# Order of loads, weight spreading and projections at the head of an attention and expert-lookup kernel

## The chip, the cores and the metric

The kernel runs on one Trainium2 chip, as one program on 8 NeuronCores; each core computes two of the sixteen batches and no core waits for another. The metric is device time in microseconds, of the slowest core. All times below are of the chip.

## What is computed

A gated cross-attention layer, then a gated expert lookup. Only the first part's beginning is touched by the change:

```python
x = x + tanh(g_xattn[0]) * attend(layernorm(x), ctx_2048, ...)     # per batch: T = 128 tokens, HID = 256
x = x + tanh(g_ffn[0]) * lookup(layernorm(x), ...)

# in attend: 32 query heads of width 8, 8 key heads, each used by 4 query heads
q = _heads(jnp.concatenate([ssm_states, hidden_states], axis=-1) @ Wq, H)
k = _heads(hidden_states @ Wk, HK)
v = _heads(hidden_states @ Wv, HK)
ssm_k = _heads(ssm_states @ Wsk, HK)
ssm_v = _heads(ssm_states @ Wsv, HK)
scores = jnp.einsum('bhqd,bhkd->bhqk', q, k) / np.sqrt(D) + bias   # over ssm keys, then own keys
scores = jnp.where(mask, scores, -jnp.inf)                         # windows of 64 and 32 tokens back
o = softmax(scores) @ vcat
return o @ Wo
```

`hidden_states` is the normalised x, `ssm_states` is ctx_2048. So queries and keys both have two sources: source 0 is ctx, which comes from memory already transposed, and source 1 is xn_t, the normalised x, which the kernel has to compute and transpose first.

## The kernel before

The program is written out by hand: each engine has its own list of steps in a fixed order, and semaphores link them. Nothing is scheduled by a compiler, so what stands first on an engine is also waited for first. All data of a core fit in SBUF, and every weight is loaded once. The two batches of the core follow each other through the stages, overlapped by the order of TensorE's list (lines 1039 to 1105); the change is only in what comes ahead of the first batch's scores.

*Loads.* SyncE and ScalarE each issue DMAs from their own queue. SyncE: x of batch 0, the small constants (identity, gates, head numbers), the half of wq for source 1, the rows of masks (max_rows), x of batch 1, then the constants and weights of later stages. ScalarE: ctx of batch 0, the half of wq for source 0, wk_in (the keys' weights of both sources), wv, ctx of batch 1.

*Norm of x.* DVE takes the statistics (L469 to L471), GpSimd the power (L330), DVE applies it (L474). TensorE transposes the result (`transpose_xn`, L777, with the identity out of the small constants), ScalarE copies it to SBUF as xn_t (`xn_copy`, L344).

*Keys' weights.* wk_in has 64 columns for each source and half of HID. `wk_spread` (L279) copies each head four times, into wk_sb, so that the keys' products give every key head once for each of its four query heads. Before, DVE does it for both sources, four copies of 128x256, behind the norm of batch 0.

*Projections.* `project_q(0)` computes two blocks c of 128 query columns: for source 0 both blocks, then for source 1 both blocks, two products (halves k of HID) for each, accumulated in a PSUM bank for each block. `project_k(0, c)` does the same for the keys, block by block with both sources. All use the helper `mm` (L713), so most rows of TensorE have line 713 and must be told apart by their operands: banks<-ctx_sb,wq_sb are queries from ctx, banks<-xn_t,wq_sb queries from xn_t, banks<-ctx_sb,wk_sb and banks<-xn_t,wk_sb keys. A float32 product has two records in the trace.

*After the projections.* DVE spreads each block of the queries over the heads (`q_spread`, L486, semaphore q_ready), ScalarE copies each block of keys (`k_copy`, L348, semaphore k_ready). Then TensorE computes scores for the maxima: `max_both` adds mask and ALiBi rows to four banks (`max_mask`, banks<-max_rows), then the windows (`max_window`, banks<-k_op,q_op). DVE takes the maxima (L493 to L495). Behind the scores of the first batch TensorE computes a product with less_base; in this document it serves as a mark in time.

*Ones.* `keep_warm(n)` (L768) issues n products of 512 columns with ones only, into a bank that nothing reads. Eight stand at the start of TensorE's list and four between the transposes and `project_q(0)`.

## Time and profile before

| | us |
|---|---|
| median of 3 runs | 98.55 |
| lowest, highest | 97.96, 99.22 |
| the profiled execution | 98.61 |
| its span on the slowest core (core 4) | 96.8 |
| span of the other cores | 94.2 to 96.7 |
| TensorE busy on core 4 | 90.4 (93%) |
| DVE, ScalarE, GpSimd busy | 62.9, 30.0, 6.2 |

The span is from a core's first to its last instruction; 1.8 us of the execution's own time lie outside it. In the profile PE is TensorE, PEld its weight loads, DVE is VectorE, ACT is ScalarE, POOL is GpSimd, SP is SyncE; ACTq and SPq are the issues of DMAs. L12 is line 12 of the kernel. A matmul's duration includes its way through the array, so the pace of a series is read from starts, not durations.

### The profile page before, as it was taken

What the parts mean: (1) busy time and instruction counts of PE and PEld (TensorE: products, weight loads), DVE (VectorE), ACT (ScalarE), POOL (GpSimd) and SP (SyncE); (2) the same over time, 40 slices, a digit from 0 to 9 for tenths busy, and PEclk for the clock granted to TensorE, in tenths of its full rate; (3) what the DMA queues carried; (4) which work ended last, traced back from release to release, by engine and by line L of the source; (5) the groups of instructions that cost most, each with busy time, mean ns of one, the idle gap of its engine ahead of it and who ended that gap; (6) DMA issues with size and microseconds to landing.
All of it is one profiled execution on the core that took longest, in us unless ns stands there. A gap on an engine that the chain in (4) does not pass through costs nothing.

```text
span 96.8 us, 2993 instructions; the slowest of 8 cores (94.2 to 96.8 us)
## 1 busy us (share of the span) xinstructions
PE 90.4 (93%) x1304; PEld 74.4 (77%) x1304; DVE 62.9 (65%) x213; ACT 30.0 (31%) x66; POOL 6.2 (6%) x14
## 2 busy tenths in 40 slices
PE   6749999999999999999999999999999999699990
PEld 2127977676787876976768999998999988598860
DVE  0223355993024559979999596796999999992001
ACT  0520030067942311371896654336124200000000
POOL 7720020000000020000000000300000000000000
PEclk9999999999999999999999999999999999999999
DMA  0999940000007998990000000000000000001001
GB/s 21 201 238 244 324 162 7 0 0 7 7 0 237 298 257 285 343 317 14 0 7 3 7 0 0 0 7 0 0 10 0 0 0 0 0 7 54 0 0 54
DMA packets 5037, 7.53 MB, mean 78 GB/s; under 512 B 480, under 2 KB 3904, under 8 KB 4768
## 3 DMA queue, kind: packets, MB, share of 16 engines
q1 hardware_dynamic: 4304, 6.55, 22.5%
q10 hardware_dynamic: 720, 0.79, 3.1%
q8 instruction: 10, 0.16, 0.7%
q14 instruction: 3, 0.02, 0.1%
HBM read 7.08 MB, written 0.26 MB: 76 GB/s over the span
## 4 chain that ended last, share of the span: by engine, by line
PE 72%; DVE 19%; DMA 3%; issue 1%; ACT 1%; POOL 1%; POOLq 0%
PE banks L713 39%; PE banks L1035 8%; PE banks L1004 8%; PE banks L969 4%; DMA x_in<-x 3%; DVE probs L285 3%; PE banks L1022 3%; DVE hots L628 2%; DVE top_i L555 2%; PE banks L985 2%; PE banks L950 2%; PE banks L768 2%; PE banks L933 2%; DVE top_s L546 2%; DVE hots L618 1%; DVE hs L646 1%
## 5 line engine op out<-in xcount | busy, mean ns | idle before, releaser
L1004 PE MATMUL banks<-xn_t,down_sb 128*128 128x128 f32 x128 | 15.5, 277 | 0.0
L1004 PEld LDWEIGHTS banks<-xn_t,down_sb 128*128 128x128 f32 x128 | 14.8, 192 | 0.2 <-issue 0.2
L1035 PE MATMUL banks<-up_sb,hs 128*128 128x256 f32 x64 | 14.2, 381 | 0.0
L1035 PEld LDWEIGHTS banks<-up_sb,hs 128*128 128x128 f32 x64 | 12.0, 190 | 1.5
L373 ACT ACTIVATE probs<-banks 128x512 f32<-128x512 f32 x16 | 8.4, 601 | 3.4 <-PE banks L713 3.4
L409 ACT ACTIVATE hs<-banks 128x512 f32<-128x512 f32 x8 | 4.8, 595 | 9.3 <-PE banks L1004 9.2
L713 PE MATMUL banks<-q_op,k_op 32*32 32x128 f32 (+1 forms) x224 | 7.4, 284 | 0.0
L495 DVE TENSOR_REDUCE m_neg<-banks 128x4 f32<-128x640 f32 x8 | 6.5, 813 | 0.0
L486 DVE TENSOR_TENSOR q_op<-banks,small 128x512 f32<-128x512 f32 x4 | 2.8, 691 | 5.7 <-PE banks L713 5.7
L713 PEld LDWEIGHTS banks<-k_op,q_op 32*128 32x128 f32 x128 | 5.1, 186 | 1.7 <-issue 1.7
L713 PE MATMUL banks<-k_op,q_op 32*128 32x160 f32 (+2 forms) x128 | 6.3, 295 | 0.0
L713 PEld LDWEIGHTS banks<-q_op,k_op 32*32 32x32 f32 (+1 forms) x224 | 5.4, 138 | 1.1 <-ACT probs L373 0.2
L768 PE MATMUL banks<-const-bfloat16-1.0 128*128 128x512 bf16 x12 | 5.5, 629 | 0.8 <-PEq L1204 0.8
L330 POOL TENSOR_TENSOR rstd<-var_eps,half_neg 128x1 f32<-128x1 f32 x4 | 2.6, 645 | 55.5 <-DVE var_eps L471 55.5
L646 DVE TENSOR_TENSOR hs<-banks,hs 128x512 f32<-128x512 f32 (+1 forms) x10 | 5.2, 572 | 0.2 <-PE banks L1022 0.2
L651 DVE SCALAR_TENSOR_TENSOR x_in<-banks,gates,x_in 128x256 f32<-128x256 f32 x2 | 1.0, 479 | 6.4 <-PE banks L1035 6.4
L713 PE MATMUL banks<-probs,v_near 128*32 128x128 f32 x128 | 5.1, 276 | 0.0
L628 DVE TENSOR_TENSOR hots<-iotas,ib 128x2048 bf16<-128x2048 bf16 x4 | 4.9, 1218 | 0.0
L469 DVE BATCH_NORM_STATS2 stats<-x_in 128x6 f32<-128x256 f32 x4 | 1.7, 424 | 4.2 <-DMA x_in<-x 4.1
L546 DVE MAX8 top_s<-sims 128x8 f32<-128x128 f32 x16 | 3.3, 278 | 1.6 <-ACT sims L403 1.6
L555 DVE FIND_INDEX8 top_i<-top_s,sims 128x8 uint32<-128x128 f32 x16 | 4.3, 281 | 0.0
L1022 PE MATMUL banks<-probs,hots 128*128 128x64 bf16 x96 | 3.2, 193 | 1.0 <-DVE probs L285 1.0
(104 smaller groups left out, 150.2 us busy)
## 6 DMA issues: line engine op xcount, KB each, us to landing
down_sb<-down_t SPq DMA_DIRECT2D x1, 2048.0 KB, 11.0
up_sb<-up SPq DMA_DIRECT2D x1, 2048.0 KB, 17.1
fwq_sb<-fwq SPq DMA_DIRECT2D x1, 512.0 KB, 6.7
ctx_sb<-ctx_t ACTq DMA_DIRECT2D x2, 128.0 KB, 5.8
x_in<-x SPq DMA_DIRECT2D x2, 128.0 KB, 5.6
wq_sb<-wq ACTq DMA_DIRECT2D x1, 256.0 KB, 5.2
wq_sb<-wq SPq DMA_DIRECT2D x1, 256.0 KB, 6.9
wo_sb<-wo SPq DMA_DIRECT2D x1, 256.0 KB, 6.0
```

The lines of the kernel that those rows point to most:

```text
L373: nc.scalar.activation(probs[:, kv, :], banks[:, near_bank[b][kv // 2] + kv % 2, :], ACT.Exp).then_inc(near_exp, 1)
L409: nc.scalar.activation(hs[b][:, 4 * c:4 * c + 4, :].rearrange("p a t -> p (a t)"), banks[:, 4 + c % 2, :], ACT.Silu).then_inc(hs_ready, 1)
L495: v.tensor_reduce(m_neg[b][:, kv, 2:4], src[:, :, MAX_AT[2]:MAX_AT[4]].rearrange("p g (n k) -> p g n k", n=2), AX_X, ALU.max, negate=True) ...
L546: best[half].append(mark(v.max(top_s[b][:, half, h], sims[b][:, half, h])))
L555: last = v.max_index(top_i[:, half, h], top_s[b][:, half, h], sims[b][:, half, h])
L628: v.tensor_tensor(hot2[b][:, qs], numbers(iota2, NK), paired(ib[:, 1, :], half, NK), ALU.is_equal)
L646: v.tensor_tensor(h, coef_ps[b][c].rearrange("p (g j a) -> p a j g", j=4, a=NI1)[:, first:end], h, ALU.mult).then_inc(act_ready, 1)
L713: return nc.tensor.matmul(out, lhs, rhs, start=start, stop=stop, skip_group_check=True)
L768: nc.tensor.matmul(to, one.broadcast_to([128, 128]), one.broadcast_to([128, 512]), start=True, stop=True)
L1004: last = nc.tensor.matmul(banks[:, 4 + c % 2, i * T:(i + 1) * T], down_sb[:, k, a * NK:(a + 1) * NK], xn2_t[b][:, k, :], start=(k == 0), s ...
L1022: last = nc.tensor.matmul(to[:, gi, :], hot2[b][:, gg // 2, :, gg % 2], w_hot1[b][:, part, gg // 2, :, gg % 2], start=(part == 0), stop=(p ...
L1035: last = nc.tensor.matmul(up_ps[b][:, 0:HID], hs[b][:, a, :], up_sb[:, a, :], start=(a == 0), stop=(a == NI1 - 1))
```

## The change

Five things, all in the head of the program. ScalarE issues wk_in first, then ctx and the low half of wq. The keys' weights of source 0 are spread by two copies of ScalarE ahead of its tanh, those of source 1 by DVE as before; each source has its own semaphore. TensorE computes keys of source 0 (both blocks), queries of source 0, keys of source 1, queries of source 1, in place of all queries and then all keys. The first mask product no longer waits for queries and keys: the masks of pair 1 wait for both blocks of queries, those of pair 2 for both blocks of keys, and the windows wait for their block of keys. The twelve products of ones stand all at the start.

```diff
--- before.py
+++ after.py
@@ -214,7 +214,7 @@
         pool_cleared = sem("pool_cleared")
         v_set = sem("v_set")
         gates_ready = sem("gates_ready")
-        wk_ready = sem("wk_ready")
+        wk_ready = [sem(f"wk_ready{a}") for a in range(NSRC)]
         var_ready = sem("var_ready")
         rstd_ready = sem("rstd_ready")
         xn_ready = sem("xn_ready")
@@ -277,7 +277,7 @@
             heads = wk_in[:, a, :, :].rearrange("p k (h d) -> p k h d", d=D)
             for k in range(KC):
                 last = copy(wk_sb[:, a, k], heads[:, k].unsqueeze(2).broadcast_to([128, NKV, NJ, D]))
-            last.then_inc(wk_ready, 1)
+            last.then_inc(wk_ready[a], 1)
 
         def weighed(engine, b, half, part):
 
@@ -409,11 +409,13 @@
                     nc.scalar.activation(hs[b][:, 4 * c:4 * c + 4, :].rearrange("p a t -> p (a t)"), banks[:, 4 + c % 2, :],
                                          ACT.Silu).then_inc(hs_ready, 1)
 
+            act.dma_start(wk_in[:, :, :, :], wk[:, :, :, :]).then_inc(wk_loaded, 16)
             act.dma_start(ctx_sb[0][:, :, :], ctx_t[0, :, :, :]).then_inc(ctx_loaded[0], 16)
             act.dma_start(wq_sb[:, 0:KC, :], wq[:, 0:KC, :]).then_inc(wq_loaded[0], 16)
-            act.dma_start(wk_in[:, :, :, :], wk[:, :, :, :]).then_inc(wk_loaded, 16)
             act.dma_start(wv_sb[:, :, :, :], wv[:, :, :, :]).then_inc(wv_loaded, 16)
             act.dma_start(ctx_sb[1][:, :, :], ctx_t[1, :, :, :]).then_inc(ctx_loaded[1], 16)
+            act.wait_ge(wk_loaded, 16)
+            wk_spread(nc.scalar.copy, 0)
             act.wait_ge(small_loaded, 16)
             nc.scalar.activation(gates[:, :], small[:, C_GATE:C_GATE + 2], ACT.Tanh).then_inc(gates_ready, 1)
             xn_copy(0)
@@ -654,7 +656,6 @@
             att_stats(0)
             att_norm(0)
             dve.wait_ge(wk_loaded, 16)
-            wk_spread(v.tensor_copy, 0)
             wk_spread(v.tensor_copy, 1)
             dve.wait_ge(small_loaded, 16)
             v.tensor_copy(bident[:, :], ident).then_inc(bident_ready, 1)
@@ -712,19 +713,17 @@
 
                 return nc.tensor.matmul(out, lhs, rhs, start=start, stop=stop, skip_group_check=True)
 
-            def project_q(b, cs=range(NC)):
+            def project_q(b, cs=range(NC), sources=range(NSRC)):
 
                 if b and 0 in cs:
                     pe.wait_ge(ctx_loaded[b], 16)
                     pe.wait_ge(v_ready, 1)
                     pe.wait_ge(xn_t_ready, b + 1)
-                for a in range(NSRC):
+                for a in sources:
                     if b == 0 and a == 0:
                         pe.wait_ge(wq_loaded[0], 16)
-                        pe.wait_ge(ctx_loaded[0], 16)
                     elif b == 0:
                         pe.wait_ge(wq_loaded[1], 16)
-                        pe.wait_ge(xn_t_ready, 1)
                     for c in cs:
                         for k in range(KC):
                             last = mm(q_ps[b][c], wq_sb[:, KC * a + k, 128 * c:128 * c + 128], src[a][b][:, k, :],
@@ -732,19 +731,24 @@
                         if a:
                             last.then_inc(q_projected, 1)
 
-            def project_k(b, c):
-
-                if b == 0 and c == 0:
-                    pe.wait_ge(wk_ready, NSRC)
-                elif b and c:
+            def project_k(b, c, sources=range(NSRC)):
+
+                if b and c:
                     pe.wait_ge(q_ready[1], 1)
-                for a in range(NSRC):
+                for a in sources:
+                    if b == 0 and c == 0:
+                        pe.wait_ge(wk_ready[a], 1)
+                        if a:
+                            pe.wait_ge(xn_t_ready, 1)
+                        else:
+                            pe.wait_ge(ctx_loaded[0], 16)
                     to = k_ps[b][c].rearrange("p (m a t) -> p a m t", a=NSRC, t=QB)[:, 1 - a]
                     for k in range(KC):
                         heads = wk_sb[:, a, k, NG4 * c:NG4 * c + NG4].rearrange("p h j d -> p (h j d)")
                         last = mm(to, heads, src[a][b][:, k, :],
                                   start=(a == 0 and k == 0), stop=(a == 1 and k == KC - 1))
-                last.then_inc(k_projected, 1)
+                    if a:
+                        last.then_inc(k_projected, 1)
 
             def project_v(b):
 
@@ -779,11 +783,14 @@
 
             def max_mask(b, p):
 
-                if p % 2 == 0:
-                    pe.wait_ge(q_ready[b], p // 2 + 1 if b else NC)
-                    pe.wait_ge(k_ready, NC * b + p // 2 + 1)
+                if b and p % 2 == 0:
+                    pe.wait_ge(q_ready[1], p // 2 + 1)
                 if (b, p) == (0, 0):
                     pe.wait_ge(max_rows_loaded, 2 * 16)
+                elif (b, p) == (0, 1):
+                    pe.wait_ge(q_ready[0], NC)
+                elif (b, p) == (0, 2):
+                    pe.wait_ge(k_ready, NC)
                 elif (b, p) == (1, 0):
                     pe.wait_ge(o_normed, NC)
                 elif (b, p) == (1, 1):
@@ -809,12 +816,14 @@
 
                 max_mask(b, 2 * c)
                 max_mask(b, 2 * c + 1)
+                pe.wait_ge(k_ready, NC * b + c + 1)
                 for n in range(NBLK):
                     max_window(b, 2 * c, n)
                     max_window(b, 2 * c + 1, n)
 
             def max_alone(b, p):
                 max_mask(b, p)
+                pe.wait_ge(k_ready, NC * b + p // 2 + 1)
                 for n in range(NBLK):
                     max_window(b, p, n)
 
@@ -1036,12 +1045,14 @@
                 if NI1 - 1 in groups:
                     last.then_inc(up_done, 1)
 
-            keep_warm(8)
+            keep_warm(12)
             transpose_xn(0)
-            keep_warm(4)
-            project_q(0)
-            project_k(0, 0)
-            project_k(0, 1)
+            project_k(0, 0, (0,))
+            project_k(0, 1, (0,))
+            project_q(0, sources=(0,))
+            project_k(0, 0, (1,))
+            project_k(0, 1, (1,))
+            project_q(0, sources=(1,))
             max_both(0, 0)
             max_both(0, 1)
             near_windows(0, 0)
```

TensorE at the start of its list, before:

```order
L768 MATMUL banks<-const-bfloat16-1.0 128x512 x8
L777 MATMUL banks<-small,xn 128x128 [waits xn_ready,small_loaded]
L777 MATMUL banks<-small,xn 128x128
L768 MATMUL banks<-const-bfloat16-1.0 128x512 x4
L713 MATMUL banks<-ctx_sb,wq_sb 128x128 [waits ctx_loaded0,wq_loaded0]
...
L713 MATMUL banks<-xn_t,wq_sb 128x128 [waits xn_t_ready,wq_loaded1]
...
L713 MATMUL banks<-ctx_sb,wk_sb 128x4x32 [waits wk_ready]
...
L713 MATMUL banks<-max_rows 128x512 [waits max_rows_loaded,k_ready,q_ready0]
```

and now:

```order
L772 MATMUL banks<-const-bfloat16-1.0 128x512 x12
L781 MATMUL banks<-small,xn 128x128 [waits xn_ready,small_loaded]
L781 MATMUL banks<-small,xn 128x128
L714 MATMUL banks<-ctx_sb,wk_sb 128x4x32 [waits ctx_loaded0,wk_ready0]
...
L714 MATMUL banks<-ctx_sb,wq_sb 128x128 [waits wq_loaded0]
...
L714 MATMUL banks<-xn_t,wk_sb 128x4x32 [waits xn_t_ready,wk_ready1]
...
L714 MATMUL banks<-xn_t,wq_sb 128x128 [waits wq_loaded1]
...
L714 MATMUL banks<-max_rows 128x512 [waits max_rows_loaded]
...
L714 MATMUL banks<-max_rows 128x512 [waits q_ready0]
...
L714 MATMUL banks<-k_op,q_op 128x64 [waits k_ready]
```

Four ones went to the front, the keys' products from ctx went ahead of the queries', the last four products ahead of the masks are queries from xn_t, and the one wait ahead of all masks has become three.

ScalarE at the start of its list, as a difference (- before, + now):

```order
-L412 DMA ctx_sb<-ctx_t 128x256
-L413 DMA wq_sb<-wq 128x512
-L414 DMA wk_in<-wk 128x256
+L412 DMA wk_in<-wk 128x256
+L413 DMA ctx_sb<-ctx_t 128x256
+L414 DMA wq_sb<-wq 128x512
 L415 DMA wv_sb<-wv 128x256
 L416 DMA ctx_sb<-ctx_t 128x256
-L418 ACT_TABLE_LOAD
-L418 ACTIVATE gates<-small 128x2
+L279 ACT_TABLE_LOAD
+L279 COPY wk_sb<-wk_in 128x256 x2
+L420 ACTIVATE gates<-small 128x2
```

wk_in moved from third to first, ctx and the low half of wq one place back, and two copies stand ahead of the tanh of the gates. On DVE two of the four copies into wk_sb are gone; the rest of its list is as it was.

## Rows read from the trace of the kernel before

**Rows 1.** Spans and granted clock of three of the eight cores

```profile
core 4: 96.8 us, clock 1.000
...
core 5: 95.6 us, clock 1.000
...
core 7: 94.2 us, clock 0.997
```

**Rows 2.** Chain of waits of core 4: start us, us, what

```profile
6.27 0.66 PE banks L777 x2
...
6.93 1.71 PE banks L768 x4
...
8.64 9.83 PE banks L713 x132
```

**Rows 3.** Timeline, the first less_base product on cores 4, 5 and 7

```profile
18.49 0.38 PE L713 MATMUL banks<-bident,less_base 128*128 128x512 bf16 x1
...
17.25 0.38 PE L713 MATMUL banks<-bident,less_base 128*128 128x512 bf16 x1
...
15.87 0.38 PE L713 MATMUL banks<-bident,less_base 128*128 128x512 bf16 x1
```

**Rows 4.** Timeline of core 4: start us, us, engine, line, operation, xcount

```profile
8.43 1.92 PE L713 MATMUL banks<-ctx_sb,wq_sb 128*128 128x128 f32 x8
...
10.13 1.92 PE L713 MATMUL banks<-xn_t,wq_sb 128*128 128x128 f32 x8
...
12.90 0.61 PE L713 MATMUL banks<-ctx_sb,wk_sb 128*128 128x128 f32 x4
...
13.35 0.61 PE L713 MATMUL banks<-xn_t,wk_sb 128*128 128x128 f32 x4
...
13.89 0.60 PE L713 MATMUL banks<-max_rows 35*128 35x512 bf16 x4
...
14.43 1.27 PE L713 MATMUL banks<-k_op,q_op 32*128 32x64 f32 x32
```

**Rows 5.** Timeline: core 4's copies, and core 1's table load and tanh

```profile
6.97 0.37 ACT L344 COPY xn_t<-banks 128x256 f32<-128x256 f32 x1 [1.47 <-PE banks L777]
...
8.83 0.90 DVE L279 COPY wk_sb<-wk_in 128x256 f32<-128x256 f32 x4 [2.71 <-DMA wk_in<-wk]
...
3.09 1.28 ACT L418 ACT_TABLE_LOAD   x1 [3.09 <-issue]
...
4.38 0.20 ACT L418 ACTIVATE gates<-small 128x2 f32<-128x2 f32 x1
```

**Rows 6.** Core 4: ctx's DMA, DMA issues to landing, sums from 8 to 12

```profile
L412 ACTq DMA_DIRECT2D ctx_sb<-ctx_t x1: 401/401/401, 0.7 to 0.7; - x1
DMA to landing us min/median/max: 3.7/3.7/3.7
...
wq_sb<-wq ACTq DMA_DIRECT2D x1, 256.0 KB, 5.2
wk_in<-wk ACTq DMA_DIRECT2D x1, 128.0 KB, 7.2
...
8.00:12.00 4.00, 4.00 (x19) 3.91 (x18) 1.72 (x6) 0.00 (x0) 0.00 (x0) 1.00 1.04 296
```

**Rows 7.** DMA issue of wk_in on core 5

```profile
wk_in<-wk ACTq DMA_DIRECT2D x1, 128.0 KB, 8.0
```

**Rows 8.** Timeline of core 2, two rows, and of core 3, one

```profile
9.63 1.06 PE L713 MATMUL banks<-xn_t,wq_sb 128*128 128x128 f32 x8
...
10.28 1.29 DVE L486 TENSOR_TENSOR q_op<-banks,small 128x512 f32<-128x512 f32 x2 [0.66 <-PE banks L713]
...
8.87 1.16 PE L713 MATMUL banks<-xn_t,wq_sb 128*128 128x128 f32 x8 [1.07 <-DMA wq_sb<-wq]
```

**Rows 9.** Timeline of core 0: transposes, then queries from ctx

```profile
7.26 0.44 PE L777 MATMUL banks<-small,xn 128*128 128x128 f32 x2 [2.92 <-DMA small<-small_in]
...
8.52 1.92 PE L713 MATMUL banks<-ctx_sb,wq_sb 128*128 128x128 f32 x8
```

## The prediction

> **What bounds the kernel now.** I read the views in this order. First the spans of the cores [rows 1]: the metric is the slowest of eight, and core 4 takes 96.8 us where core 7 takes 94.2. The program is the same on both, so I asked where the 2.6 us arise. The chain of waits of core 4 [rows 2] runs through the first load of x, the norm, two transposes, four products of ones and then TensorE without a gap up to the product with less_base. So the head of the program lies wholly on the path. The row of that less_base product on three cores [rows 3] settles the rest: it starts at 18.49, 17.25 and 15.87 us on cores 4, 5 and 7, and these cores end at 96.8, 95.6 and 94.2. The difference is 78.3 or 78.4 us on each. Behind this product the program takes the same time wherever the head ends, at least down to 15.87. Whatever the change gives or takes in the slowest core's head reaches the result one to one, and nothing else counts.
>
> In the head [rows 4] core 4 computes its four groups in this order: queries from ctx at 8.43, queries from xn_t at 10.13, keys, masks at 13.89, windows at 14.43. From the first window to less_base are 18.49 - 14.43 = 4.06 us, which I call the fixed stretch. A group of four products (the trace has two records for each, so x8) takes 1.70 us from start to start for the queries (10.13 - 8.43), and 2 x 0.45 = 0.90 us for the keys (13.35 - 12.90 is half a group). The granted clock is 1.00 all the time, but the pace shows that TensorE runs at its level of 1.2 GHz until the keys and at 2.4 GHz from there; the first eight products of ones, 3.57 us for 8 x 512 columns, are at the low level too.
>
> **The change part by part.**
>
> *Ones.* Four products are taken out between the transposes and the projections and put at the start. On core 4 the second stretch of them is 1.71 us on the path [rows 2]. Twelve at the low level take 12 x 3.57 / 8 = 5.36 us at most and run to 6.1; the transposes start at 6.27 because xn is ready only then, so the four cost nothing in their new place on this core. On a core with an earlier xn they can delay the transposes by up to half a microsecond, and that is covered by the wait for the load below; without that cover it would cost what it delays.
>
> *Keys' weights.* ScalarE gets two copies of 128x256, DVE loses two of four. The trace has no such copy on ScalarE from SBUF; the nearest row is xn_t, 0.37 us for the same shape [rows 5]. Two are 0.74, bounded by 0.4 below (DVE's four took 0.90, 0.22 each) and 1.5 above (twice the row). They start when the table is loaded, at 4.4, or when wk_in lands. It is now the first transfer on ScalarE's queue, where ctx landed 3.7 us after its issue, at 4.4 [rows 6]. So source 0 is spread by 5.2 (at most 6.0), ahead of the transposes' end at 6.9. DVE's half follows xn at 6.1 and is done by 6.6, before xn_t. tanh of the gates moves behind the copies and ends some 0.7 us later; xn_t, which stands behind it on ScalarE, waits for the transposes until 6.97 anyway. I cost all of it at nothing.
>
> The trace shows tanh starting at 4.38 on core 1, 0.01 us after the table load ends at 4.37 [rows 5]. The Trainium skill, page "ScalarE: Activation LUTs", section "What ACT_TABLE_LOAD costs", puts a drain of about 1.4 us behind each load. By that rule the spread would end at 6.6 instead of 5.2, which is still ahead of the transposes' end on core 4, and the sum would not change; the row shows no such drain.
>
> *The loads, and this is the term that decides.* On ScalarE's queue the order was ctx, wq (low half), wk_in and becomes wk_in, ctx, wq. The products keys-from-ctx need wk_in and ctx. The queries-from-ctx need the low half of wq, which moves from second place, with 256 KB and 5.2 us to landing (6.4), to third. The DMA engines are full (share 1.04 of sixteen engines between 8 and 12 us), and times to landing grow with the place in the queue: 3.7, 5.2 and 7.2 us for ScalarE's first three [rows 6]. Ahead of and with wk_in stood 128 + 256 + 128 KB on this queue, and 128 + 71 + 256 KB on SyncE's; ahead of and with wq stand the same 512 KB now and SyncE's are unchanged. So wq's low half should land when wk_in did: at 1.65 + 7.2 = 8.85 on core 4 and 9.65 on core 5 [rows 6, 7]. Bounds: 1.65 + 5.2 = 6.85 if it keeps its own time to landing, and 9.65 as the latest seen. I take 8.85 as typical and 9.15 to 9.65 as the slowest of eight.
>
> The Trainium skill, page "DMA: Bandwidth & Descriptors", section "Issuing engines are not separate DMA queues", says that transfers of the different issuing engines run on the same 16 DMA engines and interleave. By that rule a transfer's place in the total of bytes decides, and the sum is the one with 8.85; the growing times to landing agree.
>
> *The order of the products.* TensorE is through transposes and keys-from-ctx by 6.27 + 0.66 + 0.90 = 7.8 us at the high level, 8.6 at the low, so it then waits for wq. From the landing L on: queries-from-ctx 0.90, keys-from-xn_t 0.90, then queries-from-xn_t, at the high level. Behind these last the head now has a wait that was covered: on core 2 [rows 8] the queries-from-xn_t start at 9.63 and DVE's two spreads run from 10.28 for 1.29 us, to 11.57, which is 1.94 us after the start. Before, sixteen records of keys stood behind that, 1.8 us; now the masks of the second pair wait for both spreads, and all of TensorE stands behind them. Then two masks, 0.27 (half of 14.43 - 13.89), with 0.05 for the wake-up. The first window starts at L + 0.90 + 0.90 + 1.94 + 0.05 + 0.27 = L + 4.06. Both key copies of ScalarE (0.37 each) end within 0.8 us of the keys' end and are covered by the spreads. DVE's statistics of the second batch stand between spreads and maxima as before; the maxima need the filled windows, and the 1.27 us of the windows' row [rows 4] cover them.
>
> *The sum.* Core 4: 8.85 + 4.06 = 12.91 against 14.43, 1.5 us earlier. But core 5 comes to 9.65 + 4.06 = 13.71 (it was at 17.25 - 4.06 = 13.19). The early cores lose, the late ones gain; they all become as late as their load. The slowest of eight goes from 14.43 to between 13.2 (L = 9.15) and 13.7, on average 13.45, so 1.0 us is gained: 98.61 - 1.0 = 97.6 for the profiled execution, which stands 0.06 above the median of the runs. I predict 97.6 us, about 1% less. A measurement of this kernel can tell about 2% from no change, so this is within.
>
> **The rivals.**
>
> *The load is not late (A).* If wq's low half lands by 7.7, TensorE never waits: transposes at 6.27, three groups of 0.90 from 6.9, last queries at 9.6, window at 11.9. On core 0, where the small constants landed late and the transposes started at 7.26 [rows 9], it is 12.9. The slowest window between these, at 12.4, gives 98.61 - 14.43 + 12.4 = 96.6; at 11.9 it is 96.1. For it: this very transfer took 5.2 us to landing, on core 4, in second place. Against it: the queue's growing times to landing.
>
> *The clock is low behind the wait (B), the case on the slow side.* TensorE now stands idle between the ones and the transposes and again ahead of the queries-from-ctx. On core 0 it sat idle for 2.92 us, computed the transposes fast (0.44 us for two) and then the queries slowly again, 1.92 us for the eight records, at the low level [rows 9]. If the slowest core is low from L on, two groups cost 0.80 more each, the spreads are released 0.65 later, two masks cost 0.27 more: 2.5 us. With L = 8.95 the window is at 15.5, 1.1 later than now, 99.7 us; with L = 9.65, 100.4. It decides as soon as the slowest core's L is over 7.9 at the low level. Against it: on core 3 TensorE waited 1.07 us for wq and ran the next eight records in 1.16 us, at the high level [rows 8]; and the ones now run almost up to the transposes.
>
> The Trainium skill, page "TensorE: Matmul & The Clock Gate", states the same two levels and that idle gaps bring the low one back; it would make B's price the same 2.5 us, and core 0's rows agree that it occurs.
>
> *The change does not do what it says (C):* the exposed wait for the spreads and the later load eat all that the ones give, on a slowest core with L above 10.3: 98.6 or a little more. Only core 5's row points there.
>
> **How the numbers follow.** Forecast 0.70, A 0.17, B 0.08, C 0.05. The forecast's own spread is L from 8.8 to 9.9 on the slowest core, so 97.2 to 98.3; to hold eight in ten with part of A and B the range is 96.1 to 98.9. Faster by over 2% means below 96.6 us: half of A and a little of the forecast, with more room because the bounds of L reach so low, 0.18. Slower by over 2% is above 100.5: the end of B, 0.03. Within: 0.79.
>
> **What would show it.** In the profile of the changed kernel: an idle stretch on TensorE ahead of queries-from-ctx that ends with the DMA wq_sb<-wq of ScalarE's queue, at 8.5 to 9.7 us, on most cores; a time to landing of about 7 us for it; the last queries' eight records in about 1.1 us; then about 1 us idle ahead of a mask, released by DVE's q_op; first windows of all cores within 1.5 us of each other; less_base to the end unchanged at 78.3. It would be wrong if wq lands before 8, if queries or keys run at 1.70 for a group on the slowest core, if the ScalarE copies end after the transposes, or if the span behind less_base changes.

## The result and the profile after

The changed kernel took 99.61, 100.64 and 101.19 us against a median of 98.88 for the kernel before; the ratio is 1.020 (95% interval 1.012 to 1.028), so it is slower, and whether by more than 2% the interval leaves open. In a second measurement (e5) ten runs of it had a median of 99.39 us (97.58 to 99.91) against 98.49 for ten of before, 0.9% more; the ratio there is 1.003 (0.994 to 1.013) and by itself shows no difference. Runs of 108 to 111 us, in which two cores of a die have a clock of 0.83, occur with the kernel before, the changed kernel and e8, and stand in no number here; the ratios and their intervals also leave out each kernel's runs over 1.5% above its fastest, which drops 101.19 from the first ratio and all but the three shortest of the ten runs from the second, so that medians and single times are given too.

I had forecast 97.6 us. First the spans and granted clocks of all cores:

```profile
core 0: 94.3 us, clock 1.000
core 1: 96.1 us, clock 1.000
core 2: 97.6 us, clock 0.983
core 3: 97.8 us, clock 0.983
core 4: 97.9 us, clock 0.983
core 5: 95.1 us, clock 1.000
core 6: 94.4 us, clock 1.000
core 7: 99.4 us, clock 0.966
```

Four cores have a clock of 1.000 and take 94.3 to 96.1 us, which is what cores of the kernel before take. Four have 0.983 or 0.966 and take 97.6 to 99.4 us. The cores of before in [rows 1] have 1.000 and 0.997. A core at 0.98 is nothing new, though: before has one as well, its second slowest.

```profile
core 0: 96.7 us, clock 0.982
```

The chain of waits of core 7, the slowest (start us, us, what):

```profile
1.65 8.68 DMA wq_sb<-wq
...
10.37 5.50 PE banks L714 x24
...
15.90 0.70 DVE q_op L488
```

Before, the chain of the head went through x, the norm and the ones [rows 2]. Now it begins with the transfer of the low half of wq, which is issued at 1.65 us and needs 8.7. It was issued at 1.16 us and took 5.2 before [rows 6]. The timeline of core 7 in the head (the rows that answer to [rows 4] and [rows 5]):

```profile
0.77 5.10 PE L772 MATMUL banks<-const-bfloat16-1.0 128*128 128x512 bf16 x12 [0.77 <-PEq L1215]
...
3.09 1.28 ACT L279 ACT_TABLE_LOAD   x1 [3.09 <-issue]
...
4.38 0.71 ACT L279 COPY wk_sb<-wk_in 128x256 f32<-128x256 f32 x2
...
5.91 0.41 PE L781 MATMUL banks<-small,xn 128*128 128x128 f32 x2
...
6.16 1.06 PE L714 MATMUL banks<-ctx_sb,wk_sb 128*128 128x128 f32 x8
...
10.37 2.08 PE L714 MATMUL banks<-ctx_sb,wq_sb 128*128 128x128 f32 x8 [3.16 <-DMA wq_sb<-wq]
...
12.24 1.92 PE L714 MATMUL banks<-xn_t,wk_sb 128*128 128x128 f32 x8
...
13.95 1.91 PE L714 MATMUL banks<-xn_t,wq_sb 128*128 128x128 f32 x8
...
15.90 0.69 DVE L488 TENSOR_TENSOR q_op<-banks,small 128x512 f32<-128x512 f32 x1 [0.16 <-PE banks L714]
...
16.65 0.39 PE L714 MATMUL banks<-max_rows 35*128 35x512 bf16 x2 [0.47 <-DVE q_op L488]
...
16.97 1.27 PE L714 MATMUL banks<-k_op,q_op 32*128 32x64 f32 x32
```

The twelve ones, ScalarE's copies at 4.38 and the transposes at 5.91 are as forecast. Keys-from-ctx run at the high pace, 1.06 us for the eight records. Then TensorE waits 3.16 us for wq, and all three groups behind the wait run at the low pace: 1.87, 1.71 us from start to start where I had 0.90, and 1.91 for the records of the third where 1.06 is the high pace. The granted clock of the stretches of core 7 says the same (columns: us, busy time of TensorE, its weight loads, DVE, ScalarE and GpSimd, then granted clock, share of the DMA engines, GB/s):

```profile
9.00:10.00 1.00, 0.00 (x0) 0.00 (x0) 0.00 (x0) 0.00 (x0) 0.00 (x0) 0.50 0.94 278
...
9.00:12.20 3.20, 1.83 (x8) 1.83 (x9) 0.00 (x0) 0.00 (x0) 0.00 (x0) 0.50 0.99 293
...
17.00:99.40 82.40, 78.62 (x1256) 66.69 (x1254) 58.95 (x201) 27.45 (x61) 2.02 (x3) 1.00 0.18 56
```

The clock is 0.50 of full speed from 9 to 12.2 us, the level of 1.2 GHz, and 1.00 again behind the head. From 9 to 10 us TensorE does nothing and the clock is already 0.50: on this core it fell inside the idle stretch. From the first window (16.97) to the end are 82.4 us, as before (96.8 - 14.43). On the core with the earliest load the head ends early:

```profile
15.99 0.38 PE L714 MATMUL banks<-bident,less_base 128*128 128x512 bf16 x1
```

This is the row of [rows 3], on core 0, with a span of 94.3: again 78.3 us from less_base to the end; on cores 0 to 6 it is 78.3 to 78.6. So the whole loss is in the head, and the fixed stretch behind it held.

### The profile page after: what moved, and what is told of

It is laid out like the page before. It is cut to its first block, busy times and chain, and to the rows that moved or that the text cites. A ratio compares the mean times of both kernels' runs of the same rounds, so it can differ in the third digit from the quotient of the medians.

```text
span 99.4 us, 2990 instructions; the slowest of 8 cores (94.3 to 99.4 us)
## 1 busy us (share of the span) xinstructions
PE 91.2 (92%) x1304; PEld 74.9 (75%) x1304; DVE 62.4 (63%) x211; ACT 30.7 (31%) x68; POOL 6.2 (6%) x14
## 4 chain that ended last, share of the span: by engine, by line
PE 68%; DVE 18%; DMA 9%; ACT 1%; issue 1%; ACTq 1%
PE banks L714 38%; DMA wq_sb<-wq 9%; PE banks L1044 8%; PE banks L1013 7%; PE banks L978 4%; DVE probs L285 3%; PE banks L1031 3%; DVE hots L630 2%; DVE top_i L557 2%; PE banks L994 2%; PE banks L959 2%; PE banks L942 2%; DVE top_s L548 2%; DVE hots L620 1%; DVE hs L648 1%; PE banks L949 1%
## 5 line engine op out<-in xcount | busy, mean ns | idle before, releaser
L714 PE MATMUL banks<-ctx_sb,wq_sb 128*128 128x128 f32 x16 | 3.4, 364 | 3.2 <-DMA wq_sb<-wq 3.2
L714 PEld LDWEIGHTS banks<-ctx_sb,wq_sb 128*128 128x128 f32 x16 | 2.8, 259 | 3.5 <-DMA wq_sb<-wq 3.3
L772 PEld LDWEIGHTS banks<-const-bfloat16-1.0 128*128 128x128 bf16 x12 | 1.7, 144 | 3.5 <-issue 3.5
```

The lines of the kernel that those rows point to most:

```text
L714: return nc.tensor.matmul(out, lhs, rhs, start=start, stop=stop, skip_group_check=True)
L772: nc.tensor.matmul(to, one.broadcast_to([128, 128]), one.broadcast_to([128, 512]), start=True, stop=True)
```

## Experiments

In all of them the theories are these. Theory 1: TensorE's idle stretch ahead of the products that wait for a load lets its clock fall, and the slowest core is one on which this happened. Theory 2: the load itself comes too late, and the clock adds nothing.

**e1: ones in the gap.** Six more ones between keys-from-ctx and queries-from-ctx of the changed kernel.

```diff
             project_k(0, 1, (0,))
+            keep_warm(6)
             project_q(0, sources=(0,))
```

> The changed kernel with six more products of ones between keys-from-ctx and queries-from-ctx, where TensorE waits for wq (1.0 to 3.2 us in the profile of after). Theory 1 (the wait lets TensorE's clock fall, and the slowest core pays for it): with at most 2 us idle the clock stays at its high level on most cores, no core has a mean granted clock under 0.98 in its span, the first window starts 4.1 us behind the landing of wq, the slowest core is 97.5 to 98 us in span at a landing of 10.4 and the time falls by 1 to 2.5 us against the changed kernel, to 98.5. Theory 2 (the load alone: wq lands late and all stand behind it): the clock does not matter, time within 0.5 us of the changed kernel, 100 to 101.

Ten runs, 97.88 to 98.62 us, median 98.02, ratio to before 1.000 (0.996 to 1.003). No core had a granted clock under 0.996 in any run, and in none was the slowest core over 96.8 us. Timeline of core 1, the slowest in the profiled run:

```profile
6.79 1.47 PE L772 MATMUL banks<-const-bfloat16-1.0 128*128 128x512 bf16 x6
...
9.79 1.16 PE L714 MATMUL banks<-ctx_sb,wq_sb 128*128 128x128 f32 x8 [1.53 <-DMA wq_sb<-wq]
...
10.78 1.06 PE L714 MATMUL banks<-xn_t,wk_sb 128*128 128x128 f32 x8
...
11.68 1.06 PE L714 MATMUL banks<-xn_t,wq_sb 128*128 128x128 f32 x8
...
13.99 1.27 PE L714 MATMUL banks<-k_op,q_op 32*128 32x64 f32 x32
```

wq lands at 9.8 us here, later than on all but one core of the changed kernel's profile, TensorE still waits 1.53 us for it, and yet the first two groups take 0.99 and 0.90 from start to start and the third has the same 1.06 of the high pace. Products that compute nothing and that stand in idle time only take the loss away. Theory 2 alone is refuted. It does not become faster than before either: the first window is at 13.99, 4.20 us behind the landing of wq, because the load is late.

**e2 and e11: all keys' products first.**

```diff
             project_k(0, 0, (0,))
             project_k(0, 1, (0,))
-            project_q(0, sources=(0,))
             project_k(0, 0, (1,))
             project_k(0, 1, (1,))
+            project_q(0, sources=(0,))
             project_q(0, sources=(1,))
```

> The changed kernel with all keys' products (from ctx and from xn_t) ahead of all queries' products. Theory 1: keys-from-xn_t (0.9 us) fill part of the wait for wq and leave the path behind it, so the first window starts wq's landing + 3.2 instead of + 4.1, and fewer cores fall to the low clock (idle at most 2.3 instead of 3.2 us): 1 us less from the order and up to 2 from the clock, 97.5 to 99. Theory 2: 0.9 us less and no more, the clock as in after: 99.5 to 100.

97.04 to 97.19 us in four runs, ratio 0.991 (0.989 to 0.994): faster than before, by less than 2%, and below every run of the changed kernel. No fallen clock. Core 3, the slowest:

```profile
9.66 1.16 PE L714 MATMUL banks<-ctx_sb,wq_sb 128*128 128x128 f32 x8 [1.85 <-DMA wq_sb<-wq]
...
12.97 1.27 PE L714 MATMUL banks<-k_op,q_op 32*128 32x64 f32 x32
```

Keys-from-xn_t moved from behind the wait into it. The first window is 3.31 us behind the landing of wq, where the changed kernel has 4.2 at the high clock. The repeat on another chip:

> e2 once more on another chip, to rank it beside e9: no fallen clock, 97.1 us, 0.9% below before. If e2's four runs were lucky, cores with two and more microseconds of idle time ahead of the queries fall to 0.98 and such runs take 98 to 99.

Three runs of 96.79 to 97.20 us without a fallen clock, and one of 98.45 with one core at 0.982, which was the slowest. Median 97.12, ratio 0.983 (0.979 to 0.987) without that run. In the two profiled runs TensorE still idles for 1.4 to 1.9 us on the late cores and no core falls; the run with the fall has no trace, so its idle stretch is not known.

**e3: the ones alone.** The kernel before, with the twelve ones at the start.

```diff
-            keep_warm(8)
+            keep_warm(12)
             transpose_xn(0)
-            keep_warm(4)
             project_q(0)
```

> The kernel before with one part of the change: twelve products of ones at the start and none behind the transposes. Loads, spreading and order of the products as before. Theory 1: queries-from-ctx start at 7.4 instead of 8.4, wq's halves have landed at 6.4 and 8.5, keys wait for wk_in (8.9 on a typical core, 9.7 on the latest) and its spread (0.9): first window at 12 to 13.3 against 14.4, the time is 1 to 1.5 us below before, 97.0 to 97.5. If the ones behind the transposes were needed to keep the clock up, some cores fall to 0.98 and the time is 98.5 or more.

Ten runs, and they fall in two groups: four without a fallen clock, 96.68 to 97.14 us, and six with one or two cores at 0.982, 97.54 to 98.52, in which such a core is the slowest each time. The two sentences of the expectation describe these two groups, the first 0.3 us too high, the second by up to 1. Over all ten the median is 97.86, against 98.00 for sixteen runs of before, and the ratio, which rests on the five shortest, is 0.994 (0.989 to 0.999): by themselves the ones gain next to nothing. In the profiled run the row of core 4 shows it: queries-from-xn_t after an idle stretch at the low pace, 1.81 us for eight records.

```profile
9.17 1.81 PE L713 MATMUL banks<-xn_t,wq_sb 128*128 128x128 f32 x8 [1.63 <-DMA wq_sb<-wq]
```

**e7: e3 with ones in its gap.**

```diff
             transpose_xn(0)
-            project_q(0)
+            project_q(0, sources=(0,))
+            keep_warm(6)
+            project_q(0, sources=(1,))
```

> The kernel before with twelve ones at the start and six more where e3 stood idle, between the queries from ctx and those from xn_t (idle there 0.4 to 1.6 us in e3, and one core of eight fell to 0.98 in about half of its runs, 98.3 us, against 96.7 in the runs without). Theory 1: no core falls any more, all runs near 96.7 to 97.1, median 1.3% under before. If the fallen clock in e3 comes from something else than the idle stretch, the two groups of times stay and the median is 97.5 to 98.

96.75 to 97.40 us in four runs, none with a fallen clock; median 97.14, ratio 0.987 (0.979 to 0.994). On core 3, the slowest, the same queries now take 1.05 us:

```profile
8.54 1.47 PE L768 MATMUL banks<-const-bfloat16-1.0 128*128 128x512 bf16 x6
...
9.85 1.05 PE L713 MATMUL banks<-xn_t,wq_sb 128*128 128x128 f32 x8
```

**e4: the loads alone.** The kernel before with wk_in ahead of ctx and wq.

```diff
+            act.dma_start(wk_in[:, :, :, :], wk[:, :, :, :]).then_inc(wk_loaded, 16)
             act.dma_start(ctx_sb[0][:, :, :], ctx_t[0, :, :, :]).then_inc(ctx_loaded[0], 16)
             act.dma_start(wq_sb[:, 0:KC, :], wq[:, 0:KC, :]).then_inc(wq_loaded[0], 16)
-            act.dma_start(wk_in[:, :, :, :], wk[:, :, :, :]).then_inc(wk_loaded, 16)
```

> The kernel before with one part of the change: wk_in first on ScalarE's queue, then ctx and wq. Ones, spreading and order of the products as before (both sources of wk_in are still spread by DVE, which is early now). If the new order of loads is what makes wq late (8.5 to 10.4 as in after), queries-from-ctx start at 8.5 to 10.4 instead of 8.4, and the first window is at landing + 4.1 or later: 1 us slower than before with the clock high, over 2 us with it low, 99.5 to 101. If the load order does no harm, 98.5 to 99.

100.38 to 100.96 us, ratio 1.028 (1.024 to 1.033). This part of the change by itself costs as much as the whole change in the first measurement, and more than in the second. All queries and keys stand behind the late wq, and the four ones behind the transposes end long before it lands. Core 6, the slowest:

```profile
5.96 1.03 PE L768 MATMUL banks<-const-bfloat16-1.0 128*128 128x512 bf16 x4
...
9.74 2.08 PE L713 MATMUL banks<-ctx_sb,wq_sb 128*128 128x128 f32 x8 [2.74 <-DMA wq_sb<-wq]
...
11.61 1.91 PE L713 MATMUL banks<-xn_t,wq_sb 128*128 128x128 f32 x8
```

The idle stretch is 2.74 us, the ones before it run at the high pace (1.03 us for four), the queries behind it at the low. A fall is not needed for the loss: in two of the four runs the slowest core has a clock of 1.000 (99.2 and 99.0 us), and in the profiled run the four cores at 1.000 compute queries-from-ctx at the low pace, three of them for the whole group, behind four ones at the low pace. Those three had not risen yet, and end at 97.4 to 97.7 us.

**e6: the change without its order of loads.** The changed kernel with ScalarE's loads in the order of before; spreading and ones stay as changed.

```diff
-            act.dma_start(wk_in[:, :, :, :], wk[:, :, :, :]).then_inc(wk_loaded, 16)
             act.dma_start(ctx_sb[0][:, :, :], ctx_t[0, :, :, :]).then_inc(ctx_loaded[0], 16)
             act.dma_start(wq_sb[:, 0:KC, :], wq[:, 0:KC, :]).then_inc(wq_loaded[0], 16)
+            act.dma_start(wk_in[:, :, :, :], wk[:, :, :, :]).then_inc(wk_loaded, 16)
```

> The changed kernel with one part undone: ScalarE issues ctx, wq, wk_in in the order of before. Order of products, spreading and ones as in the change. Now keys-from-ctx stand first on TensorE and wait for wk_in (8.4 to 9.7) and its copy on ScalarE (0.7): idle from 6.3 to 9.2 or later, longer than in the changed kernel, and all four groups stand behind it. Theory 1: the clock falls on most cores; with the clock high the first window is at landing + 0.7 + 0.9 + 4.1 = 14.6, with it low 3.3 later; time 101 to 103. Theory 2 (what hurts is the load order alone): 98.5 to 99.5, as wk_in's old place is then the good one.

101.58 to 102.24 us, ratio 1.035 (1.027 to 1.043), and all eight cores have a fallen clock in every run. Keys-from-ctx wait for wk_in and its copies, 4.26 us on core 0, and three groups follow at the low pace:

```profile
10.36 2.08 PE L714 MATMUL banks<-ctx_sb,wk_sb 128*128 128x128 f32 x8 [4.26 <-ACT wk_sb L279]
...
12.23 1.92 PE L714 MATMUL banks<-ctx_sb,wq_sb 128*128 128x128 f32 x8
```

The new order of the products needs the new order of loads. The order of loads alone (e4) and the rest without it (e6) both lose; with both, less is lost than in e6 beside it (101.88 against 99.39, medians).

**e5: the changed kernel again.**

> The changed kernel once more, beside the others on one chip. Theory 1 (the wait for wq lets the clock fall): in every run some cores have a mean granted clock of 0.98 or less and these are the slowest, 97.5 to 99.5 in span, while cores at 1.00 stay within 94 to 96.5; time 99.6 to 101, about 2 to 3% over before. If the first runs were an accident of one chip: 98 to 99 and most runs without a fallen clock.

Nine of ten runs have one to three cores at 0.98, and one of these is the slowest each time: 98.99 to 99.91 us. The tenth run has none, and takes 97.58. The mechanism is as expected; the size was not, the medians differ by 0.9% and not by 2 to 3%. The two profiled runs suggest why: wq landed at 8.2 to 9.4 us here and at up to 10.4 in the first, and no core here has the 0.966 of the first run's core 7. Two cores of this run:

```profile
core 1: 96.0 us, clock 1.000
...
core 6: 97.6 us, clock 0.983
```

Both have the same load time within 0.03 us (wq at 9.41 and 9.44) and nearly the same idle stretch (2.10 and 2.01 us). Core 6 fell and lost 1.6 us against core 1. Its clock came back in the second group behind the wait:

```profile
9.44 2.08 PE L714 MATMUL banks<-ctx_sb,wq_sb 128*128 128x128 f32 x8 [2.01 <-DMA wq_sb<-wq]
...
15.20 1.27 PE L714 MATMUL banks<-k_op,q_op 32*128 32x64 f32 x32
```

From landing to first window it needs 5.76 us. Core 1 is the one on which the groups run as I had worked out:

```profile
9.41 1.16 PE L714 MATMUL banks<-ctx_sb,wq_sb 128*128 128x128 f32 x8 [2.10 <-DMA wq_sb<-wq]
...
11.30 1.06 PE L714 MATMUL banks<-xn_t,wq_sb 128*128 128x128 f32 x8
11.95 1.29 DVE L488 TENSOR_TENSOR q_op<-banks,small 128x512 f32<-128x512 f32 x2 [5.54 <-PE banks L714]
...
13.61 1.27 PE L714 MATMUL banks<-k_op,q_op 32*128 32x64 f32 x32
```

From the landing at 9.41 to the first window at 13.61 are 4.20 us.

**e8: e2 with three ones and the queries by blocks.**

```diff
             project_k(0, 1, (1,))
-            project_q(0, sources=(0,))
-            project_q(0, sources=(1,))
+            keep_warm(3)
+            project_q(0, (0,))
+            project_q(0, (1,))
```

> e2 (all keys' products first, 97.1 us) with three ones behind the keys' products, and the queries computed block by block, so that DVE's first spread starts behind one block's two sources. The idle stretch ahead of the queries shrinks by up to 0.6 us; no core falls. The spreads end 2.7 us behind the landing of wq instead of 2.85, the first window 0.15 us earlier: 96.9, range 96.5 to 97.3, the best of all. If the block order does nothing, 97.1 as e2; if the three ones delay the cores whose wq lands early, this changes no slowest core.

96.75, 96.89 and 97.70 us in three runs, none with a fallen clock; ratio 0.989 (0.977 to 1.000). The times can't tell 0.15 us, but the trace can. Core 1, the slowest:

```profile
9.45 0.71 PE L714 MATMUL banks<-ctx_sb,wq_sb 128*128 128x128 f32 x4 [1.04 <-DMA wq_sb<-wq]
...
12.60 1.27 PE L714 MATMUL banks<-k_op,q_op 32*128 32x64 f32 x32
```

From landing to first window are 3.15 us where e2 has 3.31: the order by blocks gives what was expected.

**e9: e7 with the spread on two engines.** DVE copies the weights of source 0, ScalarE those of source 1 behind xn_t; each source has its own semaphore again (the diff shows the copies only).

```diff
+            act.wait_ge(wk_loaded, 16)
+            wk_spread(nc.scalar.copy, 1)
             k_copy(0, 0)
...
-            wk_spread(v.tensor_copy, 1)
```

> e7 (order of loads and products of before, twelve ones at the start, six between the two sources of the queries) with the keys' weights spread by both engines: DVE source 0 (0.49 us for two copies), ScalarE source 1 behind its copy of xn_t (0.71). In e7 four copies of DVE take 0.90 behind the landing of wk_in and the keys wait for them on the cores that end last. Theory: keys start up to 0.4 us earlier there, first window of the slowest core at 12.8 instead of 13.2, no fallen clock, 96.8 us against 97.1. If the path of the slowest core goes through the queries' load and not through the spread, nothing changes: 97.1.

Two runs without a fallen clock, 96.92 and 97.20 us, and two with one core fallen, 98.97 and 99.56. The first two are no different from e7 (96.75 to 97.40), the other branch of the expectation; on e7's slowest core, too, the keys follow the queries without a wait for the spread. The other two say that my "no fallen clock" was wrong. Core 0 of the profiled run:

```profile
7.51 1.91 PE L714 MATMUL banks<-ctx_sb,wq_sb 128*128 128x128 f32 x8 [0.58 <-DMA wq_sb<-wq]
...
8.68 0.71 ACT L279 COPY wk_sb<-wk_in 128x256 f32<-128x256 f32 x2 [1.34 <-DMA wk_in<-wk]
...
9.21 2.41 PE L769 MATMUL banks<-const-bfloat16-1.0 128*128 128x512 bf16 x6
...
11.46 1.05 PE L714 MATMUL banks<-xn_t,wq_sb 128*128 128x128 f32 x8
...
12.35 0.61 PE L714 MATMUL banks<-ctx_sb,wk_sb 128*128 128x128 f32 x4
```

The copies at 8.68 (ScalarE's, the slower ones) are done long before the keys at 12.35. The granted clock falls to 0.50 at 7.7 us, just after queries-from-ctx began at 7.51, behind an idle stretch of 1.23 us ahead of the transposes (the small constants came late) and one of 0.58 ahead of wq. So it fell ahead of the ones that were to keep it up, and the six ones then cost 2.25 us instead of 1.31 in e7. Filling products are a gain at the high level and a cost at the low one.

**e10: four ones at the start.** e2 with `keep_warm(4)` in place of `keep_warm(12)`.

> e2 (keys' products first, twelve ones, 97.1 us) with four ones at the start instead of twelve. TensorE then works until 2.9 us and rests until the transposes at 5.6 to 6.3. Theory 1 (what TensorE did before the projections sets its level there): the groups run at the low pace, 1.70 us instead of 0.90 for each, two of them ahead of the landing of wq and two behind it; the first window is 1.5 to 2.5 us later, time 98.6 to 99.6. Rival (the twelve ones do nothing, only the idle stretch ahead of the queries counts): 97.1 as e2.

97.48 to 98.89 us, median 98.21 against 97.12 for e11 beside it, ratio to before 0.995 (0.989 to 1.000). Core 2, the slowest:

```profile
6.31 1.92 PE L714 MATMUL banks<-ctx_sb,wk_sb 128*128 128x128 f32 x8
...
8.02 1.92 PE L714 MATMUL banks<-xn_t,wk_sb 128*128 128x128 f32 x8
...
9.73 1.40 PE L714 MATMUL banks<-ctx_sb,wq_sb 128*128 128x128 f32 x8
```

Both keys' groups take 1.71 us from start to start, so the ones at the start do set the level of what follows. The median lies 0.4 us below my range of 98.6 to 99.6; in the profiled run the clock has risen when the queries' groups begin, or rises during the first.

**e12: e2 with six ones.**

```diff
             project_k(0, 1, (1,))
+            keep_warm(6)
             project_q(0, sources=(0,))
```

> e2 and e11 (all keys' products first; one of their eight runs had a core at 0.98 and took 98.4) with six ones between the keys' and the queries' products, 1.3 us at the high level, which ends at 8.9 to 9.5 us: about when wq lands on the slowest cores. Theory 1: no run has a fallen clock, all between 96.8 and 97.5, median 97.1 to 97.2, 1 to 1.5% below before. If the idle stretch ahead of the queries is not what lowers the clock, about one run in eight still takes 98.4.

Twelve runs, 96.96 to 97.61 us, median 97.23, no fallen clock in any; ratio 0.992 (0.988 to 0.995). In the profiled run the ones end at 8.9 to 9.8 us, and on seven of eight cores the queries follow them without a wait for wq; whether fewer would do was not tried.

The runs together ("fallen" is a mean granted clock from 0.96 to 0.985 on at least one core):

| kernel | runs | with a fallen core, us | without, us |
|---|---|---|---|
| before, beside e1 to e12 | 48 | 34: 97.39 to 99.74 | 14: 97.07 to 99.28 |
| changed, both measurements | 13 | 12: 98.99 to 101.19 | 1: 97.58 |
| changed, gap filled (e1) | 10 | 0 | 97.88 to 98.62 |
| keys first (e2, e11) | 8 | 1: 98.45 | 7: 96.79 to 97.20 |
| keys first, gap filled (e12) | 12 | 0 | 96.96 to 97.61 |
| keys first, three ones in the gap, queries by blocks (e8) | 3 | 0 | 96.75 to 97.70 |
| keys first, four ones at the start (e10) | 4 | 0 | 97.48 to 98.89 |
| ones only (e3) | 10 | 6: 97.54 to 98.52 | 4: 96.68 to 97.14 |
| ones, gap filled (e7) | 4 | 0 | 96.75 to 97.40 |
| ones, gap filled, two engines spread (e9) | 4 | 2: 98.97, 99.56 | 2: 96.92, 97.20 |
| loads only (e4) | 4 | 4: 100.38 to 100.96 | none |
| changed, loads in the order of before (e6) | 4 | 4: 101.58 to 102.24 | none |

The first line is a warning. In the kernel before runs with and without a core at 0.98 take the same time (medians 98.4 and 98.3). Its profile suggests why: on its slow cores most of the head is at the low level in any case, core 0 after a fall and core 4 because it had not risen [rows 4]. A mean clock under 0.985 marks a loss only where the level was high ahead of the fall, as behind the twelve ones.

## Why the prediction was wrong

**Right: the place.** That only the head counts, and that 78.3 us lie behind less_base, holds on the changed kernel's cores (78.3 to 78.6 us).

**Right: what costs nothing.** ScalarE's two copies take 0.71 us (I had 0.74) and start at 4.38, where the table load of 3.09 + 1.28 ends, without a drain. They are done before the transposes. The Trainium skill's page "ScalarE: Activation LUTs", section "What ACT_TABLE_LOAD costs", has a drain behind the load; these rows show none here.

**Right in kind, short in size: the load.** TensorE waits for the low half of wq on all cores, at 7.7 to 10.4 us in one profiled run and 8.2 to 9.4 in the other. I took 9.15 to 9.65 for the slowest core; core 7 had 10.37. That is up to 1 us of the error in the first measurement and none in the second. The cores also differ more than I had: wq lands before 8 on two of them, which I had named as a sign of being wrong, and the first windows lie between 11.93 and 16.97 us and not within 1.5 of each other.

**Right: the sum at the high level.** L + 4.06 is 4.20 as measured (1.00, 0.89, 1.94, and 0.37 for the wake-up and two masks, where I had 0.90, 0.90, 1.94 and 0.32). The one run of the changed kernel in which no core fell took 97.58 us, and the forecast was 97.6; it is a single run without a trace, so part of that agreement may be chance. A slip in the prediction: L from 8.8 to 9.9 gives 97.0 to 98.1 us by its own sum, not 97.2 to 98.3.

**Wrong: the level behind the wait.** The step that failed is "From the landing L on: queries-from-ctx 0.90, keys-from-xn_t 0.90, then queries-from-xn_t, at the high level", and with it the chance of 0.08 for rival B. Twelve of thirteen runs are rival B. Its price was right for a core that stays low through all three groups: on core 7 the groups cost 1.87 + 1.71 instead of 1.80 together, the spreads end 2.64 us behind the start of the last queries (15.90 + 0.69 - 13.95) instead of 1.94, which is 2.5 us more with the masks as before. B with L = 9.65 was given as 100.4 us, and the first measurement has 99.6 to 101.2. For the other fallen cores the price was too high. On cores 2, 3 and 4 of that run and core 6 of e5, all at 0.983, the clock comes back during the second or third group, and from landing to first window are 5.54 to 5.82 us against 4.20, so 1.3 to 1.6 more. The second measurement, with 98.99 to 99.91, has only such falls.

The miss of 3.6 us in the profiled run comes apart so, from core 7's first window at 16.97 against 13.45 in the forecast: 1.0 from the landing (10.37 against 9.39), 0.1 from the high-level sum (4.20 against 4.06) and 2.4 from the clock (6.60 against 4.20). By this estimate the same run without the fall takes 98.8 us, slightly below the top of the stated range.

Why I gave it so little: I took core 3's 1.07 us idle with a high clock behind it [rows 8] as the typical case, and core 0's [rows 9] as a rare one. But I had myself put the landing at 8.85 and the end of keys-from-ctx at 7.8 on core 4, whose transposes start late; on cores with an earlier xn the keys-from-ctx end at 7.2 or earlier, and with L at 9.2 or more the idle stretch is over 2 us, well above core 3's. And the metric is the slowest of eight: one core that falls is enough, so if cores fall independently a chance of one in four per core becomes nine in ten for the kernel. In e5 17 of 80 cores fell, and nine of ten runs had one. The Trainium skill's page "TensorE: Matmul & The Clock Gate", section "Why this matters for your kernels", says to leave no long idle gaps between bursts of matmuls, as the clock returns to its lower level in them. Rows of e1 and e7, with the gap filled, and of e6, with it open, agree. I used the page to price B and not to weigh it.

**The change's own parts.** The ones can gain: e3's runs without a fallen core are 0.9 to 1.3 us under the median of before beside them (96.68 to 97.14 against 98.00), which picks the good runs, but e7, with the gap filled, has it in all four (median 97.14 against 98.49). The order of loads loses: e4 is 2.6 us slower (100.63 against 98.00). The order of products was not run alone: the change with the loads of before (e6) loses 3.4 us, and with the new loads e2 repairs it by moving one line. The spreading on two engines and the three waits in place of one were not taken out of the change alone either. What the order of the products shall give, it gives only if every group that does not need the late load stands ahead of it.

## What to carry to other kernels

Ask of every wait that a change puts ahead of TensorE's work on the path not only how long it is but what clock the work behind it will have, and raise the chance by the number of cores, since the slowest counts. Where a load must be late, put all work that does not need it in front, and if idle time is left, fill it with products that nothing reads, no longer than the wait on the slowest core, and see that the level is still high when they start. Take a change that has several parts apart: here one part could gain over 1 us and another lost 2.6.

## What the runs showed of the hardware

The fall is not a function of the idle stretch alone. In the changed kernel's profile cores with 1.86, 2.50, 2.76 and 3.16 us of idle time ahead of the queries fell, and one with 2.21 did not; in e5 2.01 fell and 2.10 did not; in e2 and e11 the profiled cores with 1.4 to 1.9 us did not; in e6 all from 2.6 to 4.3 did. e9's core 0 fell with no stretch over 1.23 us. Nor does the fall always come inside the stretch. By the granted clock core 7 of the changed kernel fell in it, at 9.0 us; core 4 of the same run at 10.3, with TensorE busy again since 9.68; core 1 of e4 at 7.3, at the end of its four ones, with 1.83 us idle ahead of the transposes before them; and core 0 of before at 8.3, in the middle of its four ones, with 2.92 us idle ahead of the transposes. What else decides on a single core stays open.

The granted clock in the profile does not show the low level at a kernel's start: before, on core 4, it reads 1.00 all the time, while eight ones take 3.57 us and the queries 1.70 a group [rows 4], the pace of 1.2 GHz. Several of the slowest cores of before have a mean of 1.00 and spans of 97 us or more; whether they had risen late, as core 4 had, is not known, as those runs have no trace. The level has to be read from the pace in the head and from the clock only behind the first change.
